# Products of zeros in TensorE's waits, in a chain of attention and MoE stages

### What is the reference?

```python
h = tok(x)                                # rfft of overlapping patches, then a projection to 64 channels
h = h + attn0(layernorm(h))               # shifted keys in a window of 64, 4 heads
h = h + moe0(layernorm(h))                # router, top 2 of 8 experts, 64 -> 64 -> 64, gelu
h = h + attn1(layernorm(h))               # linear attention, 8 heads, two norms and a relu MLP inside
h = h + moe1(layernorm(h))                # top 2 of 8 experts, 64 -> 256 -> 64, relu
h = h + attn2(layernorm(h))               # softmax(q k) x over all tokens
h = h + moe2(layernorm(h))                # as moe1, gelu
h = h + attn3(layernorm(h))               # RWKV: norm, k v r, a scan over the tokens, second norm, channel mix
h = h + moe3(layernorm(h))                # one hidden layer, top 1 of 8 experts
```

### Which lines change?

A tile of 256 columns of zeros is cleared once by GpSimd. A new function multiplies it by itself n times into a bank of PSUM that the next use starts afresh, and the program of TensorE calls it ahead of waits: 5 times ahead of the tokens' products, 6, 7 or 10 times ahead of the transposes of each stage's norm, 8 times ahead of the values of attention 0, 2 times behind the gates of MoE 0, 5 and 2 times within attention 1, 43 times ahead of the wait for the scan of attention 3 and 11 times ahead of the wait for its second norm.

```diff
+        self.zeros = self.sb("zeros", [128, 256])
...
+def fill(nc, mem, bank, n):
+
+    for _ in range(n):
+        nc.tensor.matmul(bank[:, 0:256], mem.zeros[:, 0:128], mem.zeros[:], start=True, stop=True)
...
         def _(pool):
+            nc.gpsimd.memset(mem.zeros[:], 0.0).then_inc(S["zeroed"], 1)
...
             pe.wait_ge(S["folded"], 2)
+            pe.wait_ge(S["zeroed"], 1)
+            fill(nc, mem, mem.bank[5], 5)
...  # MoE 0
             pe.wait_ge(mem.loaded[stage], 16)
+            fill(nc, mem, mem.bank[0], 7)
             turn_pairs(nc, pe, mem.xn, mem, S, T)
...
             turn_gates(nc, pe, S, gate, mem, T)
+            fill(nc, mem, SC[1], 2)
             pe.wait_ge(S["cwt_ready"], 2)
...  # MoE 1 and 2, MoE 3, attention 2: the same 7 ahead of turn_pairs
...  # attention 1
+            fill(nc, mem, UP[1], 6)
             turn_pairs(nc, pe, xn, mem, S, T)
...
             last.then_inc(S["num_psum"], 1)
+            fill(nc, mem, UP[1], 5)
             pe.wait_ge(S["num_ready"], 2)
...
             last.then_inc(S["merged"], 1)
+            fill(nc, mem, UP[1], 2)
             for r in range(2):
                 nc.tensor.matmul(UP[r], w("w1x")[rows_of(r)], xt[rows_of(r)], start=True, stop=False)
...  # attention 0
             pe.wait_ge(mem.loaded[stage], 16)
+            fill(nc, mem, SB[0], 6)
             for half in range(2):
                 pe.wait_ge(S["xn_ready"], half + 1)
...
+            fill(nc, mem, SB[0], 8)
             pe.wait_ge(S["xs_ready"], 1)
             values(0)
...  # attention 3
             for r in range(2):
+                if r == 0:
+                    fill(nc, mem, UP[3], 10)
                 pe.wait_ge(S["xn_ready"], r + 1)
...
                 nc.tensor.matmul(bank, w(name), ht[:], start=True, stop=True).then_inc(S["kvr"], 1)
+            fill(nc, mem, UP[3], 43)
             pe.wait_ge(S["sy_ready"], 2)
...
             last.then_inc(S["x1_psum"], 1)
+            fill(nc, mem, UP[3], 11)
             pe.wait_ge(S["xn_ready"], 4)
```

More of the change, by code:

```diff
@@ L190, in stage_tok @@
         tokens = sb("tokens", [128, 512])
-        S = open_sems(nc, ctx, "tok", ("x_first", "x_second", "edge", "fold_psum", "folded",
+        S = open_sems(nc, ctx, "tok", ("x_first", "x_second", "edge", "zeroed", "fold_psum", "folded",
                                        "tokens_psum", "tokens_ready", "turned"))
@@ L930, in _ @@
             pe.wait_ge(mem.loaded[stage], 16)
+            fill(nc, mem, PT[0], 7)
             turn_pairs(nc, pe, mem.xn, mem, S, T)
```

### Where does the old version spend its time?

How to read it: one execution, slowest core, us unless ns; L and a number is a source line. 1 busy time by engine, 2 the same in 40 slices (tenths; PEclk the granted TensorE clock), 3 DMA queues, 4 the chain that set the end, 5 groups by cost and what they waited for, 6 DMA issues and landing times. The chain is left out here.

```text
span 405.0 us, 4178 instructions; the slowest of 8 cores (403.4 to 405.0 us)
## 1 busy us (share of the span) xinstructions
PE 284.0 (70%) x1430; PEld 167.8 (41%) x1430; DVE 189.4 (47%) x611; ACT 119.9 (30%) x207; POOL 59.9 (15%) x63
## 2 busy tenths in 40 slices
PE   1939969784966661999958899499994501556990
PEld 1615968673424440432232478343243101343630
DVE  0165289704464437401452355430326797441565
ACT  1013146521404010476301445167530310205000
POOL 9122014613004014000010000200003000201000
PEclk9965669855695655699995799779997655566696
DMA  8991000000000000000000000000000000000001
GB/s 176 327 331 55 2 0 1 2 0 0 2 1 0 2 0 1 0 2 0 0 1 2 0 2 0 1 2 0 0 2 0 1 0 0 0 2 0 0 1 26
DMA packets 4868, 9.50 MB, mean 23 GB/s; under 512 B 1008, under 2 KB 3824, under 8 KB 4592
## 3 DMA queue, kind: packets, MB, share of 16 engines
q1 hardware_dynamic: 3488, 8.13, 6.5%
q10 hardware_dynamic: 1360, 1.11, 1.3%
HBM read 8.98 MB, written 0.26 MB: 23 GB/s over the span
## 5 line engine op out<-in xcount | busy, mean ns | idle before, releaser
L153 POOL TENSOR_TENSOR rs<-ve,halves 128x4 f32<-128x4 f32 x22 | 24.1, 1097 | 232.2 <-DVE ve L140 232.2
L437 PE MATMUL banks<-moe_xt,img_moe 64*128 64x512 f32 x152 | 49.9, 766 | 2.4 <-DVE moe_xt L330 1.5
L637 ACT ACTIVATE moe_hid<-banks,img_moe 128x1024 f32<-128x1024 f32 x32 | 35.0, 1113 | 25.9 <-PE banks L437 25.2
L315 PE MATMUL banks<-ident,xn 128*128 128x128 f32 x24 | 8.1, 440 | 35.7 <-DVE xn L145 35.7
L680 PE MATMUL banks<-moe_hid,img_moe 128*64 128x512 f32 x128 | 31.0, 605 | 0.0
L437 PEld LDWEIGHTS banks<-moe_xt,img_moe 64*128 64x128 f32 x152 | 15.0, 228 | 27.6 <-ACT moe_hid L637 15.7
L606 DVE SCALAR_TENSOR_TENSOR moe_wy<-banks,img_moe,moe_cwb 128x1024 f32<-128x1024 f32 x6 | 7.7, 1284 | 33.1 <-PE banks L680 33.1
L315 PEld LDWEIGHTS banks<-ident,xn 128*128 128x128 f32 x24 | 3.5, 203 | 39.0 <-issue 34.7
L1360 DVE SCALAR_TENSOR_TENSOR attn_p<-attn_e,attn_ws,attn_p 128x384 f32<-128x384 f32 x24 | 16.9, 703 | 0.7
L821 PE MATMUL banks<-img_moe,moe_hid 128*128 128x512 f32 x32 | 16.3, 662 | 0.0
L680 PEld LDWEIGHTS banks<-moe_hid,img_moe 128*64 128x64 f32 x128 | 7.8, 136 | 19.9 <-issue 18.2
(11 more groups left out here) (272 smaller groups left out, 537.3 us busy)
## 6 DMA issues: line engine op xcount, KB each, us to landing
img_moe<-image_moe SPq DMA_DIRECT2D x2, 1582.0 KB, 20.2
img_moe<-image_moe SPq DMA_DIRECT2D x1, 937.0 KB, 24.6
img_moe<-image_moe SPq DMA_DIRECT2D x1, 710.0 KB, 12.8
raw<-x ACTq DMA_DIRECT2D x2, 256.0 KB, 8.6
raw<-x SPq DMA_DIRECT2D x2, 256.0 KB, 9.1
img_attn<-image_attn SPq DMA_DIRECT2D x1, 451.0 KB, 22.9
img_attn<-image_attn SPq DMA_DIRECT2D x1, 433.5 KB, 11.3
img_attn<-image_attn SPq DMA_DIRECT2D x1, 385.0 KB, 13.4
```

Of the source, the lines that this page charges most:

```text
L153: nc.gpsimd.tensor_tensor(part(mem.rs, g), part(mem.ve, g), part(mem.halves, g), ALU.pow).then_inc(sems["rstd_ready"], 1)
L315: last = nc.tensor.transpose(banks[k // 2][:, 128 * (k % 2):128 * (k % 2) + 128], tokens[:, 2 * k:2 * k + 2, :].rearrange("p a c -> p (a c ...
L437: last = nc.tensor.matmul(banks[:, 512 * r:512 * r + 512], w1[rows_of(r), 128 * chunk:128 * chunk + 128], xt[rows_of(r), 0:512], start=Tru ...
L637: nc.scalar.activation(hid[:, n % RING], HB[n % 2][:], ACT.Relu if relu else ACT.Gelu, bias=b1[:, chunk:chunk + 1]).then_inc(S["hid_ready" ...
```

### What were the times without the change?

| | |
|---|---|
| median of 3 runs | 407.5 us (407.21 to 407.64) |
| profiled execution | 406.8 us, span 405.0 us |
| spans of the 8 cores | 403.4 to 405.0 us |
| mean granted TensorE clock, by core | 0.751 to 0.764 |
| PE busy | 284.0 us (70%) |
| DVE busy | 189.4 us (47%) |
| ACT busy | 119.9 us (30%) |
| POOL busy | 59.9 us (15%) |

### Faster or slower?

Change in run time: -4.1%.

The changed kernel takes 391 us (390.75 and 391.35 us in two executions): ratio to before 0.9594, interval 0.9571 to 0.9617, and of 407.57 us that is 16.5 us less. In four more executions, of 398.55 to 401.39 us, the profiled one among them, two cores of one die had a lower mean clock (0.829 to 0.838) than the other six (0.877 to 0.897), so their times are left out, and all rows of after are of core 1, on the other die (span 387.8 us). Lines of the file moved: L168 is the filler, L146 the norm's last step, L325 the transposes.

The account below looks back on a forecast made before the run. Where VectorE is not the limit, TensorE's time bounds the kernel: 116 us of slow products would be 58 us shorter, less 6 us, half of 52 on the path (26 us), 1 us more taken off: 382.0 us, range 368.0 to 396.0.

Parts of the forecast that it names:

- The strongest way to the other side: All fillers: zeros do not hold the clock up; about 32 us lost, 440 us; chance of slower 0.06.
- the tail of attention 0: End of attention 0: gets no fillers, so about 6 us less of the 58 us to win.
- The 116 us: Whole kernel: TensorE busy time in 11.5 slices mostly at the lower clock; 58 us shorter at full clock.
- the 52 us: Whole kernel outside attention 0's tail: TensorE time to win at full clock, half of it on the path, 26 us.
- Half on the path: Of the 52 us, half shortens the kernel, 26 us; scans, gates and evictions cover the rest.
- MoE 3's fillers were to fit: Ahead of MoE 3's transposes: seven fillers take 3.2 us at full clock, between barrier and transposes 3.5 us later.
- some 2 us lost in MoE 0 and MoE 1 each: MoE 0 and MoE 1, entered with a slow clock: fillers late by this much, mostly repaid by faster products.
- The estimates of one filler: Any filler: 0.45 us at full clock, 0.80 at the lower level; seven 3.2 or 5.6 us, the 43 19 us.

### Why was the prediction right in direction, and too large in size?

**The main cause.** Fillers of 256 columns of zeros hold TensorE's clock at its upper level through waits in which it used to fall, and the products behind them run up to twice as fast: the mean clock of a core goes from 0.752 to 0.887, TensorE's time in products from 284.1 to 247.4 us, the kernel from 407.6 to 391 us. This is shown by cutting each filler to 8 columns, with number, place and weight loads kept: clock 0.75, products 284.1 us, 410.7 us. The strongest way to the other side (zeros don't hold the clock, 440 us) is out: through the scan of attention 3 and behind it, 33.5 us long, the clock was 1.00 on core 1, with 0.50 in that stretch before and 0.50 again with the 54 fillers of the scan and the second norm left out (in this order below; the third figure from the right is the granted clock).

```profile
303.76:337.30 33.54, 28.90 (x159) 24.16 (x157) 27.89 (x53) 6.20 (x12) 3.46 (x3) 1.00 0.00 0
```

```profile
324.00:354.00 30.00, 7.58 (x38) 5.08 (x40) 22.45 (x47) 3.82 (x8) 3.46 (x3) 0.50 0.00 0
```

```profile
302.70:333.40 30.70, 6.77 (x32) 4.28 (x32) 23.53 (x48) 3.85 (x7) 3.46 (x3) 0.50 0.00 1
```

The Trainium skill, page "Perfetto Trace Analysis", section "Matmul Optimizations", says that the matmul engine scales its power with utilization, so that matmuls should run back to back. The traces agree in kind, with one caution: the busy share of the profile doesn't tell the clock, for it was 82% with the full fillers and 82% with those of 8 columns, at a clock of 0.89 and 0.75.

**The size.** The forecast was 25.5 us less, of which 16.5 came. The sum took 116 us of products in slow slices, 58 us to win, less 6 us for the tail of attention 0, and half of the other 52 on the path.

- The 116 us were read nearly right: records of the lower level cover 123 us of product time on core 4 before.
- The term that was mis-sized is the 52 us: only 36.7 came. It supposed that fillers make every stretch fast but the tail of attention 0, some 12 us of products. On core 1, 48 us of products still ran at the lower level: 22.6 in attention 0, of which the tail is 13.5, 9.2 in attention 1, 6.8 in MoE 3, 5.8 in attention 3 and 3.4 in MoE 0. The longest stretches:

```profile
30.10:37.00 6.90, 6.90 (x14) 3.69 (x13) 4.88 (x6) 2.62 (x4) 0.99 (x1) 0.51 0.28 106
50.60:57.50 6.90, 5.96 (x26) 5.73 (x27) 5.30 (x10) 3.22 (x10) 1.89 (x2) 0.51 0.00 0
74.50:95.00 20.50, 16.55 (x86) 14.96 (x85) 4.82 (x27) 4.48 (x16) 5.28 (x7) 0.50 0.00 1
139.40:156.40 17.00, 10.60 (x32) 7.89 (x33) 9.23 (x49) 1.39 (x3) 4.24 (x4) 0.50 0.00 1
337.30:351.00 13.70, 11.79 (x43) 10.45 (x42) 5.33 (x26) 0.00 (x0) 2.23 (x2) 0.50 0.00 1
357.80:364.70 6.90, 6.90 (x19) 4.41 (x19) 3.64 (x33) 0.26 (x1) 0.00 (x0) 0.51 0.00 0
```

They are two stretches inside attention 0, its tail, the end of attention 1 (which has no fillers) with the start of MoE 1, the end of attention 3 with the start of MoE 3, and MoE 3's scores and experts. That the products at the end of attention 1 are on the path was shown by filling it: on the cores where the clock then stayed up the stage took 31.8 to 32.7 us in place of 34.5 to 34.8.

- Half on the path came out, 17.2 us of span for 36.7 us of product time, 47%, but in part by luck: by stages it is anything from 3% (MoE 3) to 77% (attention 2), and it is what is left after the delays that fillers brought themselves.
- MoE 3's fillers were to fit, at 3.2 us, and the stage gained 0.06 us. Entered at the lower level, its 7 fillers took 6.19 us, the transposes ended 6.63 us into the stage in place of 5.15, and the 1.5 us lost ate what the next products won. Its scores took 4.96 us, after 5.28: the clock fell to 0.50 2.2 us into them, with no gap between them (32 instructions of 8 columns).

**Fillers where there is no wait.** The 8 fillers ahead of attention 0's values were given no price, and they have next to no wait to fill (0.6 us on cores 0 and 3, where they took 3.72 us). On core 1 there was none: the last step of the values' operand (DVE) ended at 32.41 us and the products ahead of the fillers at 33.37; the values start behind the fillers, at 38.66.

```profile
31.19 1.22 DVE L1348 TENSOR_TENSOR attn_xs<-attn_xs,attn_far 65x1024 f32<-65x1024 f32 x1 [1.85 <-POOL attn_far L1318]
28.13 5.24 PE L1479 MATMUL banks<-attn_xp,img_attn 64*128 64x512 f32 x8 [1.10 <-DVE attn_xp L1342]
33.30 5.52 PE L168 MATMUL banks<-zeros 128*128 128x256 f32 x16
38.66 2.85 PE L1484 MATMUL banks<-img_attn,attn_xs 65*96 65x64 f32 x32
```

In the kernel before, the values followed those products with no idle time:

```profile
36.80 5.38 PE L1465 MATMUL banks<-img_attn,attn_xs 65*96 65x64 f32 x32
```

That TensorE's time here is on the path is seen with fillers of 8 columns: these 8 took 3.58 us, the clock stayed as before, and the stage became some 3.5 us longer. So attention 0, with products 7.5 us shorter, got only 1.9 us shorter. No run leaves these 8 out; what they give back by a faster clock behind them is not shown.

**The late fillers.** I expected some 2 us lost in MoE 0 and MoE 1 each. MoE 0 lost nothing (transposes end 5.2 us into the stage, as before), MoE 1 1.0 us, and MoE 3, which I had not counted, 1.5 us. My reading afterwards, that this loss could be had back with fewer fillers, was wrong as well: with 4 in place of 7 in MoE 1 and MoE 3 the kernel took 392.1 and 392.6 us. MoE 3's products behind the transposes took 3.70 us in place of 1.99 on core 1, and another stage, attention 2, took 2.5 us more on half of the cores.

**The estimates of one filler** held: seven took 3.26 us at the upper level (3.2 expected), and 5.67 and 6.19 us in MoE 1 and MoE 3, entered at the lower one (5.6 expected); the 43 took 18.73 us (19 expected) and fit the scan.

What stays open is why the clock falls at one place on one core and not on the next, with the same instructions ahead of it; these runs do not settle it.

### What carries over to other kernels?

Where an engine's clock row shows the lower level in short stages between waits, price the products that run slowly, halve that as a first guess at what lies on the path (single stages here gave 3% to 77%), and then go through the stretches one by one: a stretch counts as won only if its own waits are filled, and the stage ahead leaves the clock up. Put fillers only where the engine's row shows idle time: elsewhere they are work added to the path, as in attention 0. A filler's length has two values, and at the lower level seven of them were late where they fit at the upper one, so the entry into each stage has to be looked up. Judge such a change by stages and cores, not by the total alone: the slowest core sets the time, and here it was often the one whose clock had fallen in another place.

### What did the runs show of the hardware?

The same stage of the same kernel has several lengths, by where the clock changes. With the unchanged kernel attention 2 took 45.3 us on three cores and 47.6 on five; with 4 fillers in MoE 1 and MoE 3 attention 0 took 67.0 to 71.7 us on the cores of one execution. The Trainium skill, page "TensorE: Matmul & The Clock Gate", section "What's actually happening", says that the window of the monitor behind the clock gate is free-running and isn't reset when a kernel starts. These spreads agree with it, and no run here isolates it.

The 43 fillers of 8 columns took 15.80 us, not far below the 18.73 us of those with 256 columns, and TensorE was busy all that time, yet the clock fell in their course: 0.59 was granted in that stretch, against 1.00 with the full ones.
